# Second weight to ternary form: the second pass as a sign on ScalarE

## The diff under test

For the pieces of the second weight the maximum with -1 on VectorE is replaced by Sign on ScalarE, from the same int16 values to the same fp8 destination. The pieces of the first weight keep both passes on VectorE. In each pair of heads VectorE now makes the first pass of both pieces in the steps 0 and 1 (before: in the steps 0 and 2, with the second passes in 1 and 3); ScalarE makes the signs in the steps 1 and 2, after the copies that it has in these steps. The loads, the stores and the feed-forward block wait for a semaphore of the signs where they waited for the second pass.

```diff
--- before.py
+++ after.py
@@ -266,7 +266,7 @@
         g_ev1
         l_ps l_nm l_exp l_sm l_tp l_cp a_ps at_ev at_st0
         at_st1
-        wa_ld0 wa_ld1 wa_abs tot_ps wsc wt_ld0 wt_ld1 wt_dv wt_st0 wt_st1
+        wa_ld0 wa_ld1 wa_abs tot_ps wsc wt_ld0 wt_ld1 wt_dv wt_sg wt_st0 wt_st1
         w2_ld xq_ld iv_ld h_ps sm_ps h_ev h_seam h_edge h_a1 h_a3
         h_t1 h_si h_ab h_mx m_fin m_tp m_dg m_bc q_ti q_cv ya yb ev_a ev_b r_x r_b
         o_st0 o_st1 o_st2 o_st3""".split()
@@ -340,7 +340,7 @@
                 self.sp_tern_load(sp, NPC + i + 2)
         for i in range(2):
             sp.wait_ge(S["wt_st%d" % i], 16 * (NPC - N_DIR) // 2)
-        sp.wait_ge(S["wt_dv"], 4 * NPC)
+        sp.wait_ge(S["wt_dv"], 3 * NPC)
         for i in range(2):
             sp.dma_start(
                 out=self.w2f.bitcast(BF16)[:, 8192 + i * 4096:12288 + i * 4096],
@@ -403,17 +403,19 @@
         S = self.S
         if k < 2:
             sp.wait_ge(S["wa_abs"], 2 * NPC - 1 + k)
-        elif N_DIR + 2 <= k < NPC + 2:
+        elif k < N_DIR + 2:
+            sp.wait_ge(S["wt_sg"], k - 1)
+        elif k < NPC + 2:
             sp.wait_ge(S["wt_st%d" % (k % 2)], 16 * ((k - N_DIR) // 2))
         else:
-            sp.wait_ge(S["wt_dv"], 2 * (k - 1))
+            sp.wait_ge(S["wt_dv"], 2 * (k - 1) - NPC)
         sp.dma_start(out=self.stg[k % 2], in_=self.weight_piece((k + NPC) % 32)
                      ).then_inc(S["wt_ld%d" % (k % 2)], 16)
 
     def sp_tern_store(self, sp, k):
         S = self.S
         o = (k - N_DIR) * 1024
-        sp.wait_ge(S["wt_dv"], 2 * (k + 1))
+        sp.wait_ge(S["wt_sg"], k + 1)
         sp.dma_start(out=self.w2_sp[:, o:o + 1024].rearrange(
             "p (h c) -> p h c", h=2),
                      in_=self.stg[k % 2].bitcast(BF16).rearrange(
@@ -875,7 +877,8 @@
     def pe_ffn(self, pe):
         S = self.S
         pb = self.pb
-        pe.wait_ge(S["wt_dv"], 4 * NPC)
+        pe.wait_ge(S["wt_dv"], 3 * NPC)
+        pe.wait_ge(S["wt_sg"], NPC)
         xq = self.xq.rearrange("p (tb kc c) -> p kc tb c", tb=NTB, kc=KC)
         for gt in range(NG):
             pe.wait_ge(S["xq_ld"], 16 * (gt + 1))
@@ -1183,9 +1186,8 @@
                 if h:
                     ins.then_inc(S["p_nx"], 1)
 
-    def dve_tern(self, ve, k, part):
-        S = self.S
-        w = 1 - k // NPC
+    def tern_of(self, k):
+
         st = self.stg[k % 2]
         st2 = st.rearrange("p (h c) -> p h c", h=2)
         ti = st.bitcast(I16).rearrange("p (h c) -> p h c", h=2)[:, :, 0:1024]
@@ -1197,14 +1199,28 @@
         else:
             t8 = self.w1f[:, (k - NPC) * 2048:(k - NPC + 1) * 2048].rearrange(
                 "p (h c) -> p h c", h=2)
+        return st2, ti, t8
+
+    def dve_tern(self, ve, k, part):
+
+        S = self.S
+        w = 1 - k // NPC
+        st2, ti, t8 = self.tern_of(k)
         if part == 0:
             ve.wait_ge(S["wt_ld%d" % (k % 2)], 16 * (k // 2 + 1))
             ve.tensor_scalar(ti, st2, self.recw[:, w:w + 1], 1.0, ALU.mult,
                              ALU.min).then_inc(S["wt_dv"], 1)
         else:
-            ve.wait_ge(S["wt_dv"], 2 * k + 1)
+            ve.wait_ge(S["wt_dv"], 2 * k + 1 - NPC)
             ve.tensor_scalar(t8, ti, -1.0, None, ALU.max,
                              saturate=False).then_inc(S["wt_dv"], 1)
+
+    def act_tern(self, ac, k):
+
+        S = self.S
+        ti, t8 = self.tern_of(k)[1:]
+        ac.wait_ge(S["wt_dv"], k + 1)
+        ac.activation(t8, ti, AF.Sign, saturate=False).then_inc(S["wt_sg"], 1)
 
     def dve_third_cp(self, ve, s, pr, q):
         S = self.S
@@ -1257,7 +1273,8 @@
                         self.dve_hop(ve, s, hop // 3, hop % 3)
                     hop += 1
                 if s:
-                    self.dve_tern(ve, 2 * pr + n4 // 2, n4 % 2)
+                    if n4 < 2:
+                        self.dve_tern(ve, 2 * pr + n4, 0)
                 if (pr, n4) in A1_STEPS:
                     self.dve_a1(ve, s, A1_STEPS.index((pr, n4)))
             if pr:
@@ -1578,6 +1595,8 @@
                     hop += 1
                 if (pr, n4) in A1_STEPS:
                     self.act_a1(ac, s, A1_STEPS.index((pr, n4)))
+                if s and n4 in (1, 2):
+                    self.act_tern(ac, 2 * pr + n4 - 1)
                 if s == 0 and pr and n4 < 3 and 3 * pr - 3 + n4 < N_ABS3:
                     self.act_abs(ac, 3 * pr - 3 + n4)
             ac.wait_ge(S["l3_nm"], g + 1)
```

## The program it belongs to

```python
def weight_quant(w):
    scale = 1.0 / jnp.clip(jnp.mean(jnp.abs(w)), 1e-05)
    return jnp.clip(jnp.round(w * scale), -1, 1) / scale
def bit_linear(x, w):
    xq = x + jax.lax.stop_gradient(act_quant(x) - x)
    wq = w + jax.lax.stop_gradient(weight_quant(w) - w)
    return jnp.einsum('bsd,hd->bsh', xq, wq)
...
h = bit_linear(x, w1)                     # w1: 4096 x 1024
h = silu(depthwise_conv1d(h, conv_w, conv_b))
y = bit_linear(h, w2)                     # w2: 1024 x 4096
...
s3 = softmax(q_l @ k^T)                   # the "third" stage, per head
out = s1 @ (z_star @ (s3 @ v))
x = x + attn(xn) + ffn(xn)
```

## Where the time went without the edit

| | before |
|---|---|
| median of 3 runs | 1830.16 us (1824.99 to 1834.04) |
| profiled execution, its own time | 1825.66 us |
| its span on the slowest core | 1824.1 us (1817.4 to 1824.1 over the cores) |
| TensorE busy | 1592.5 us, 87% |
| VectorE busy | 1384.3 us, 76% |
| ScalarE busy | 1095.2 us, 60% |
| L1206 (second pass), 32 of 128x2048 | median 1.23 us each |
| L1202 (first pass), 32 of 128x2048 | median 1.29 us each |

### One profiled run, no edit

The page is one execution under the profiler, slowest core; times in us unless marked ns, Lnnn a source line. Parts: engine busy times, 40 slices in busy tenths (PEclk is TensorE's granted clock), DMA queues, the critical chain, the costliest instruction groups (busy, mean ns, idle before and its releaser), DMA issues.

```text
span 1824.1 us, 30338 instructions; the slowest of 8 cores (1817.4 to 1824.1 us)
## 1 busy us (share of the span) xinstructions
PE 1592.5 (87%) x9900; PEld 787.6 (43%) x9900; DVE 1384.3 (76%) x2038; ACT 1095.2 (60%) x1628; POOL 119.6 (7%) x163
## 2 busy tenths in 40 slices
PE   3777886999977778888669999999999999999996
PEld 1444553444545443434324444444444444444442
DVE  4665667788758877776979889798897988988830
ACT  3774564778621233445767677776776768777641
POOL 1110000000010000000000110101102011020101
PEclk9999998999989999999969999999999999999999
DMA  9719554994284345547600650825708347074333
GB/s 191 181 49 211 187 201 118 224 232 139 97 160 128 111 149 178 183 161 135 92 0 1 95 74 20 114 36 85 84 1 122 46 76 92 1 110 59 43 51 46
DMA packets 61754, 195.25 MB, mean 107 GB/s; under 512 B 6656, under 2 KB 9120, under 8 KB 56224
## 3 DMA queue, kind: packets, MB, share of 16 engines
q0 software_dynamic: 27024, 69.21, 28.8%
q1 hardware_dynamic: 34576, 124.10, 21.8%
HBM read 168.11 MB, written 77.61 MB: 135 GB/s over the span
## 4 chain that ended last, share of the span: by engine, by line
PE 62%; DVE 18%; issue 11%; ACT 5%; DMA 3%; DVEq 1%; ACTq 0%; POOL 0%; SPq 0%; POOLq 0%
PE pp L942 22%; PE pp L891 16%; PE pp L542 5%; PE pp L815 4%; PE pp L731 3%; PE pp L789 3%; DVE rs L1360 2%; DVE rs L1354 2%; DMA wr<-Wv 2%; DVE rs L1398 1%; DMA rs<-x 1%; DVE rs L1376 1%; DVE wr L1202 1%; DVE wr L1206 1%; ACT rs L1698 1%
## 5 line engine op out<-in xcount | busy, mean ns | idle before, releaser
L942 PE MATMUL pp<-wr,ag 128*128 128x512 fp8e4 x2048 | 492.2, 385 | 19.4 <-ACT rs L1698 19.2
L891 PE MATMUL pp<-rs,wr 128*128 128x512 bf16 x2048 | 485.6, 382 | 21.6 <-DVE rs L1442 10.5
L942 PEld LDWEIGHTS pp<-wr,ag 128*128 128x128 bf16 x2048 | 201.9, 99 | 276.2 <-issue 48.1
L891 PEld LDWEIGHTS pp<-rs,wr 128*128 128x128 fp8e4 x2048 | 199.2, 98 | 262.1 <-issue 31.3
L1746 ACT ACTIVATE rs<-rs,cb_sb,cw_sb 128x512 f32<-128x512 f32 x256 | 194.7, 808 | 93.4 <-DVE rs L1376 93.3
L1376 DVE TENSOR_TENSOR rs<-pp,rs 128x1024 f32<-128x1024 f32 x128 | 156.9, 1225 | 82.3 <-PE pp L891 78.7
L1708 ACT ACTIVATE hx<-rs 128x512 f32<-128x512 f32 x256 | 160.0, 629 | 51.3 <-DVE rs L1360 47.7
L1684 ACT CAST ag<-rs 128x1024 bf16<-128x1024 int16 x128 | 133.1, 1047 | 86.6 <-DVE rs L1442 77.4
L1360 DVE SCALAR_TENSOR_TENSOR rs<-rs,cw_sb 128x512 f32<-128x512 f32 x256 | 180.6, 748 | 0.0
L1354 DVE SCALAR_TENSOR_TENSOR rs<-rs,cw_sb 128x512 f32<-128x512 f32 x256 | 180.1, 746 | 0.0
L1442 DVE TENSOR_TENSOR rs<-hx,pp 128x1024 int16<-128x1024 f32 x128 | 145.5, 1218 | 10.6 <-PE pp L924 10.6
(11 more groups left out here) (163 smaller groups left out, 1723.9 us busy)
## 6 DMA issues: line engine op xcount, KB each, us to landing
wr<-w1T SPq DMA_DIRECT2D x32, 1024.0 KB, 5.8
wr<-w2T SPq DMA_DIRECT2D x32, 1024.0 KB, 6.2
rs<-x SPq DMA_DIRECT2D x32, 512.0 KB, 7.0
out<-rs SPq DMA_DIRECT2D x32, 512.0 KB, 2.8
out<-x POOLq DMA_DIRECT2D x8, 2048.0 KB, 26.8
out<-bo POOLq DMA_DIRECT2D x8, 2048.0 KB, 28.6
out<-rs POOLq DMA_DIRECT2D x64, 256.0 KB, 9.5
xq_sp<-rs SPq DMA_DIRECT2D x32, 256.0 KB, 4.1
```

The lines of the kernel that those rows point to most:

```text
L891: ins = pe.matmul(pb[4 + 2 * (g % 2) + j], self.w1f[:, kc * DH + hc * 128: kc * DH + hc * 128 + 128], xq[:, kc], start=(kc == 0), stop=(kc ...
L942: ins = pe.matmul(self.pb[tb], self.h2q[:, hc * TT + tb * 128: hc * TT + tb * 128 + 128], self.w2f[:, hc * D + half * 512: hc * D + half * ...
```

## A guess before measuring

VectorE was taken to set the pace in the third stage of the second sequence, bounding the gain at 7 to 9 us. The sum was 1830 - 9 + 1 = 1822 us, range 1813 to 1831.

## Measured

Run time stayed within half a per cent, down by 0.29%.

The kernel took 1824.77 us (median of 20 runs) where the kernel before took 1829.26 us (20 runs): a ratio of 0.9971, interval 0.9961 to 0.998: by this ratio 5.3 us less, by its interval 3.7 to 7.1. Ratios and intervals leave out runs in which the cores of one die had a lower clock.

What follows compares the result with a forecast made beforehand.

Steps and rivals of the forecast that it cites:

- What sets the pace: Third stage, second sequence: VectorE sets the pace, busy 92.7 of 112.4 us; removing its second passes gains 7 to 9 us.
- the forecast's reading of the chain of waits: Last six pairs of that stage: line 1206 carries 8.3% of the chain's 112.4 us, 9.3 us in all.
- such a rise: Second sequence's third stage: the granted clock, 0.94 against 1.00 in the first sequence, may rise with denser matmuls, within the range.
- What ScalarE gives back: 16 Signs of about 2 us on mostly idle ScalarE; one or two late copies in the last pair give back 1 us.
- The earlier wish for the odd piece: Second pair, waiting for the second weight's load: VectorE asks for the odd piece one step earlier, which may cost 1 us.
- The table: Sign lacks Exp's table: 16 loads, some 20 us of ScalarE; half on the path gives 1832 us, all with draining near 1845.
- The sum: Whole kernel: 1830 - 9 + 1 = 1822 us, range 1813 to 1831.
- two losses of 1 us: Second pair: the odd piece asked for earlier may cost 1 us; last pair: 1 us given back for late ScalarE copies.

## Afterwards

### Why the prediction was right, and where it was not

The forecast was 1822 us, 8 us less; measured were 5.3 us less, inside its range. The stage in question is the third stage of the second sequence: eight pairs of heads, counted from 0, with four steps and two pieces of the second weight in each.

**What sets the pace.** Right. The forecast held that VectorE sets the pace of this stage, and that 7 to 9 us go with its second passes. Without them pairs 2 to 6 fell from 98.0 to 89.1 us. This is the main cause of the measured outcome: some 14 us of busy time left VectorE in the last six pairs, and ScalarE, idle for three quarters of them, took the signs at 1.91 us each. A run with the order of the change and the maximum left on VectorE shows the same by itself: its stage took 163.2 us, the change's 155.5, and its time was 1.001 of before (interval 0.9997 to 1.0023), the change's 0.9971 (0.9961 to 0.998). In pair 3, with the granted clock at 1.00 and TensorE busy 15.08 us in both, that run had VectorE busy 17.50 us and took 20.8; the change had 14.80 and took 18.1.

That the 8.9 us come so near to the forecast's reading of the chain of waits (9.3 us in pairs 2 to 7) is in part luck. The granted clock rose from 0.92, 0.92 and 0.95 to 1.00 in the pairs 3, 4 and 6, and by an estimate from these figures and the pairs' lengths up to some 3 of the 8.9 us came with it. The forecast had left such a rise to its range; why the clock rose is not shown.

**What ScalarE gives back.** The price of a sign was right (2 us forecast, 1.91 measured), the place of its cost wrong. The forecast gave back 1 us for copies of ScalarE that come late in the last pair. With the signs of the last two pieces cut from 1.91 to 0.42 us the last pair took 18.5 us in place of 17.5, so they cost nothing that can be seen there. A sign costs elsewhere: that of piece 12 started 1.6 us after its first pass had ended, behind a copy that waited for TensorE, and its store, with which the way to the last two loads begins, was issued 3.6 us after that end in place of 2.1. What this adds to the last pair no run measures. With the signs moved to the steps 1 and 3 they stand ahead of the Exps, and the stage took 156.5 us in place of 155.5, though the kernel's time (0.9978, interval 0.9964 to 0.9992) cannot be told from the change's.

**The earlier wish for the odd piece.** This step failed in its size. The forecast saw that VectorE now asks for the second piece of a pair one step earlier, and priced it at 1 us in the second pair, where loads were known to be late. It cost 0.6 us there, but 4.4 us in the last pair, where the forecast looked at ScalarE's copies and not at the loads: 13.1 us before, 17.5 after. With the earlier wish alone, the maximum still on VectorE, the last pair took 16.0 us.

On the slowest core the loads of this pair's two pieces follow each other by some 6.4 us in both kernels: before because the two pieces ahead of them were finished that far apart, after because the store that frees the second buffer took 5.9 us beside the first load. VectorE used to take the pieces 5.4 us apart in this pair and now wants them 2.8 us apart (651.36 and 654.17). It waited 3.9 us at the last piece (2.5 to 3.9 us over the eight cores), and TensorE, idle meanwhile, was granted a lower clock when it went on (0.58 where it had 1.00; eight matmuls 3.29 us for 1.89). With three of the loads cut to a quarter, and the signs in place, the last pair took 13.0 us at a clock of 1.00 and the kernel 0.9938 of before (interval 0.9921 to 0.9956): some 6 us of the possible gain were lost to late loads, an upper bound, as the cut loads free the transfers around them too.

**The table.** The strongest way to the other side was a table of ScalarE that lacks Sign, with two loads for each pair. It did not come: the program loads a table twice, as before.

**The sum.** 8.9 us gained in pairs 2 to 6, 0.1, 0.6 and 4.4 us lost in pairs 0, 1 and 7, and 0.7 gained behind the last pair make 4.5 us, the stage's 160.0 less 155.5, in one execution of each kernel. The runs gave 5.3 us, with an interval of 3.7 to 7.1. The forecast's sum took the upper end of its 7 to 9 us and gave back 1 us in all, though its text names two losses of 1 us; pairs 1 and 7 alone lost 5.0.

### What to carry to other kernels

When a pass moves to another engine, the passes that stay often move in time as well: look for every load that is now wanted earlier, and set the time between its issue and its use beside its transfer, in the shortest round and not in the mean one. A double buffer that is stored before it is loaded anew has a rhythm of its own (here 6.4 us between two loads), and work that asks faster waits, however light its engine has become. Check the other end too: a pass moved to an idle engine starts behind the work that stands ahead of it there (here 1.6 us late, behind a copy that waited), and should end before that engine's next work on the path.

### What was unexpected in the hardware

A store of 256 KB took 5.3 us beside a load of 1024 KB although it was issued on another engine's queue, where two others in the same stretch had a median of 2.1 us; with that load cut to a quarter, and the store back on the first queue, it took 3.2 to 3.5. A wait of 3.9 us on VectorE left TensorE busy for only 0.14 of 4.30 us, and the granted clock was 0.58 in the next 4.1 us, so the wait cost another 1.4 us in eight matmuls (3.29 less 1.89).
